# Two 16-head attentions with 8 features a head: scores in two 64-row strips on double-buffered banks, weighing and projection one tile later

### Which function is being tuned?

```python
def _L2_xattn_ref(x, y, wq, bq, wk, bk, wv, bv, wo, bo):
    q = (x @ wq + bq).reshape(B, SQ, 16, 8)
    k = (y @ wk + bk).reshape(B, SKV, 16, 8)
    v = (y @ wv + bv).reshape(B, SKV, 16, 8)
    scores = jnp.einsum('bqhd,bkhd->bhqk', q, k) / jnp.sqrt(8)
    attn = jax.nn.softmax(scores, axis=-1)
    out = jnp.einsum('bhqk,bkhd->bqhd', attn, v).reshape(B, SQ, 128)
    return out @ wo + bo

def mla(xn, ...):                      # in _L2_ffn_ref
    kk = jnp.concatenate([k, k_rope], axis=-1)     # 4 plain and 4 rotary features a head
    qq = jnp.concatenate([q, q_rope], axis=-1)
    scores = jnp.einsum('bqhd,bkhd->bhqk', qq, kk) * scale
    scores = jnp.where(causal, scores, finfo.min)
    probs = jax.nn.softmax(scores, axis=-1)
    y = jnp.einsum('bhqk,bkhd->bqhd', probs, v).reshape(B, S, 128)
    return y @ W_o
```

### What was edited?

Scores: only 8 copies of the keys are made, all on GpSimd; copy a keeps the features of head a in rows 0 to 63 and of head a+8 in rows 64 to 127. A product reads 64 rows (a strip) and gives the scores of 8 heads; still four products of 512 columns a tile, two strips times two items, the strips in different banks. The scores have two pairs of banks, the turned probabilities one bank and the weighed values one bank. The probabilities are turned in two parts of four with a copy each into a double-buffered tile. Maximum and difference are one instruction a tile each. In a slot TensorE's order is: turn the first half of t, turn the heads of t-2, scores of t+2, turn the second half of t, weigh t-1, project t-2. In the latent attention the plain and rotary features of a head are placed side by side.

```diff
@@ -98,8 +98,8 @@
         self.even_words, self.odd_words = 4096 + 256, 8704 + 256
         self.even = sb("even", [P, self.even_words])
         self.odd = sb("odd", [P, self.odd_words])
-        self.ps = [ctx.enter_context(nc.psum_tensor(f"bank{2 * i}_{2 * i + 1}", [P, 2, 512], F32))
-                   for i in range(3)]
+        self.banks = ctx.enter_context(nc.psum_tensor("bank0_5", [P, 6, 512], F32))
+        self.ps = [self.banks[:, 2 * i:2 * i + 2, :] for i in range(3)]
         self.r6 = ctx.enter_context(nc.psum_tensor("bank6", [P, 512], F32))
...
@@ -2207,6 +2207,8 @@
 PAIR = 18
 VCOLS = H // 2 * PAIR
+STRIP, STRIPS = 64, 2
+IN_STRIP = H // STRIPS
...
@@ -2257,17 +2263,21 @@
             return Signals.new(nc, f"{tag}_{name}")
         queries = [sb(f"queries{i}", [D, P]) for i in range(2)]
-        keys = [sb(f"keys{i}", [D, H, P]) for i in range(2)]
+        keys = [sb(f"keys{i}", [D, IN_STRIP, P]) for i in range(2)]
         values = [sb(f"values{i}", [P, 2, VCOLS]) for i in range(2)]
         prob = [sb(f"prob{i}", [P, H, SEQ]) for i in range(2)]
-        probT = sb("probT", [P, H // 2, P])
+        probT = [sb(f"probT{i}", [P, H // 2, P]) for i in range(2)]
         top = [sb(f"top{i}", [P, H]) for i in range(2)]
         share = [sb(f"share{i}", [P, H]) for i in range(2)]
         heads = [sb(f"heads{i}", [P, D]) for i in range(2)]
         headsT = sb("headsT", [D, P])
-        S, T, O = k.ps
+        S = [k.banks[:, i * STRIPS:(i + 1) * STRIPS, :] for i in range(2)]
+        T, O = k.banks[:, 4, :], k.banks[:, 5, 0:VCOLS]
+        turned_heads, update_rows = k.r6[:, 0:P], k.r7[:, 0:D]
         queries_ready, values_ready = sem("queries_ready"), sem("values_ready")
-        own0_ready, own1_ready = sem("own0_ready"), sem("own1_ready")
+        own_ready = sem("own_ready")
         scored, top_ready, shifted = sem("scored"), sem("top_ready"), sem("shifted")
         exp_ready, turned, probT_ready = sem("exp_ready"), sem("turned"), sem("probT_ready")
         weighed, share_ready, heads_ready = sem("weighed"), sem("share_ready"), sem("heads_ready")
@@ -2275,135 +2285,140 @@
         projected, updated, stats_done = sem("projected"), sem("updated"), sem("stats_done")
         block = ctx.enter_context(nc.Block())
         AHEAD = 2
-        def own(eng, u, s, hs, ready):
-            after(eng, scored, 2 * u - 2)
-            kt = nw.k[:, bass.ds(u * P, P)].rearrange("p (a n) -> p a n", a=1).to_broadcast(
-                [P, hs.stop - hs.start, P])
-            eng.tensor_tensor(keys[s % 2][:, hs, :], kt, spread(nw.own[:, hs], P), ALU.mult).then_inc(ready, 1)
         @block.sync
         def _(sp):
             load_next(sp)
         @block.tensor
         def _(pe):
+            def inputs_ready(u):
+                pe.wait_ge(queries_ready, u + 1)
+                pe.wait_ge(own_ready, u + 1)
+                after(pe, shifted, u - 1)
             def scores(u, s):
-                pe.wait_ge(queries_ready, u + 1)
-                pe.wait_ge(own0_ready, u + 1)
-                pe.wait_ge(own1_ready, u + 1)
-                for j in range(2):
-                    after(pe, shifted, 2 * u - 1 + j)
-                    if mask is not None:
-                        pe.matmul(S[:, j, :], k.identb[:, :], mask, start=True, stop=True)
-                    for b in range(2):
-                        rows = slice(b * SEQ, (b + 1) * SEQ)
-                        last = pe.matmul(S[rows, j, :], queries[s % 2][:, rows],
-                                         keys[s % 2][:, 8 * j:8 * j + 8, rows], start=mask is None,
-                                         stop=True, skip_group_check=mask is not None)
-                    last.then_inc(scored, 1)
-            def turn(t, s):
-                pe.wait_ge(exp_ready, t + 1)
-                after(pe, probT_ready, t)
-                for p in range(H // 2):
-                    last = pe.transpose(T[:, p // 4, (p % 4) * P:(p % 4 + 1) * P],
+                if mask is not None:
+                    for r in range(STRIPS):
+                        pe.matmul(S[s % 2][:, r, :], k.identb[:, :], mask, start=True, stop=True)
+                for b in range(2):
+                    items = slice(b * SEQ, (b + 1) * SEQ)
+                    for r in range(STRIPS):
+                        strip = slice(r * STRIP, (r + 1) * STRIP)
+                        last = pe.matmul(S[s % 2][items, r, :], queries[s % 2][strip, items],
+                                         keys[s % 2][strip, :, items], start=mask is None, stop=True,
+                                         skip_group_check=mask is not None)
+                last.then_inc(scored, 1)
+            def turn(t, s, part):
+                if part == 0:
+                    pe.wait_ge(exp_ready, t + 1)
+                after(pe, probT_ready, 2 * t + part)
+                for p in range(4 * part, 4 * part + 4):
+                    last = pe.transpose(T[:, (p % 4) * P:(p % 4 + 1) * P],
                                         prob[s % 2][:, 2 * p:2 * p + 2, :].rearrange("p h k -> p (h k)"),
                                         k.ident[:, :])
                 last.then_inc(turned, 1)
             def weigh(t, s):
-                pe.wait_ge(probT_ready, t + 1)
+                pe.wait_ge(probT_ready, 2 * t + 2)
                 pe.wait_ge(values_ready, t + 1)
-                after(pe, heads_ready, t - 1)
+                after(pe, heads_ready, t)
                 for p in range(H // 2):
                     for b in range(2):
                         rows = slice(b * SEQ, (b + 1) * SEQ)
-                        last = pe.matmul(O[rows, s % 2, p * PAIR:(p + 1) * PAIR], probT[:, p, rows],
+                        last = pe.matmul(O[rows, p * PAIR:(p + 1) * PAIR], probT[s % 2][:, p, rows],
                                          values[s % 2][:, b, p * PAIR:(p + 1) * PAIR], start=True, stop=True)
                 last.then_inc(weighed, 1)
             def turn_heads(t, s):
                 pe.wait_ge(heads_ready, t + 1)
                 after(pe, headsT_ready, t)
-                pe.transpose(k.r7[:, 0:P], heads[s % 2][:, :], k.ident[:, :]).then_inc(heads_turned, 1)
+                pe.transpose(turned_heads, heads[s % 2][:, :], k.ident[:, :]).then_inc(heads_turned, 1)
             def project(t):
                 pe.wait_ge(headsT_ready, t + 1)
                 after(pe, updated, t)
-                pe.matmul(k.r6[:, 0:D], headsT[:, :], wo, start=True, stop=True).then_inc(projected, 1)
+                pe.matmul(update_rows, headsT[:, :], wo, start=True, stop=True).then_inc(projected, 1)
             for u in range(AHEAD):
+                inputs_ready(u)
                 scores(u, u)
             def slot(t, s):
-                turn(t, s)
+                turn(t, s, 0)
+                if not is_last(t, AHEAD):
+                    inputs_ready(t + AHEAD)
+                if started(t, 2):
+                    turn_heads(t - 2, (s + 2) % 4)
                 if not is_last(t, AHEAD):
                     scores(t + AHEAD, (s + AHEAD) % 4)
-                before = not (isinstance(t, int) and t == 0)
-                if before:
-                    turn_heads(t - 1, (s + 3) % 4)
-                weigh(t, s)
-                if before:
-                    project(t - 1)
+                turn(t, s, 1)
+                if started(t, 1):
+                    weigh(t - 1, (s + 3) % 4)
+                if started(t, 2):
+                    project(t - 2)
             over_tiles(pe, slot)
+            turn_heads(TILES - 2, 2)
+            weigh(TILES - 1, 3)
+            project(TILES - 2)
             turn_heads(TILES - 1, 3)
             project(TILES - 1)
         @block.scalar
         def _(act):
             def exp(u, s):
-                act.wait_ge(shifted, 2 * u + 2)
+                act.wait_ge(shifted, u + 1)
                 act.activation(prob[s % 2][:, :, :], prob[s % 2][:, :, :], ACT.Exp, scale=scale).then_inc(
                     exp_ready, 1)
-            def copy_values(u, s):
-                after(act, weighed, u - 1)
-                act.copy(values[s % 2][:, :, :], nw.v[:, bass.ds(u * 2, 2), :]).then_inc(values_ready, 1)
-            for u in range(AHEAD):
-                copy_values(u, u)
-            exp(0, 0)
+            def copy_probT(t, s, part):
+                act.wait_ge(turned, 2 * t + part + 1)
+                if part == 0:
+                    after(act, weighed, t - 1)
+                act.copy(probT[s % 2][:, 4 * part:4 * part + 4, :], T.rearrange("p (c q) -> p c q", q=P)).then_inc(
+                    probT_ready, 1)
+            def copy_values(t, s):
+                after(act, weighed, t - 1)
+                act.copy(values[s % 2][:, :, :], nw.v[:, bass.ds(t * 2, 2), :]).then_inc(values_ready, 1)
             def copy_headsT(t):
                 act.wait_ge(heads_turned, t + 1)
                 after(act, projected, t)
```

(101 more changed lines are left out.)

### What does the profiler show before the change?

How to read it: one execution, slowest core, us unless ns; L and a number is a source line. 1 busy time by engine, 2 the same in 40 slices (tenths; PEclk the granted TensorE clock), 3 DMA queues, 4 the chain that set the end, 5 groups by cost and what they waited for, 6 DMA issues and landing times. The chain is left out here.

```text
span 2154.3 us, 44217 instructions
## 1 busy us (share of the span) xinstructions
PE 1808.5 (84%) x16191; PEld 1195.4 (55%) x16192; DVE 1336.1 (62%) x2840; ACT 759.2 (35%) x1190; POOL 548.4 (25%) x567
## 2 busy tenths in 40 slices
PE   5999999979367587899499996999799999992495
PEld 4566666643235375466254554888466666651264
DVE  4555565543777835699766885777556565553255
ACT  2333333332464542256213554222233333331121
POOL 1112212100013122466146550000212112123443
PEclk9999999999559687899798998999799999996798
DMA  7000000000000000100001000000200000005113
GB/s 184 2 2 0 0 0 0 1 20 0 11 1 1 6 0 1 33 1 0 3 9 29 0 0 1 1 0 0 79 2 1 0 0 0 0 1 113 46 47 108
DMA packets 54129, 37.91 MB, mean 18 GB/s; under 512 B 11570, under 2 KB 50708, under 8 KB 53908
## 3 DMA queue, kind: packets, MB, share of 16 engines
q1 hardware_dynamic: 51732, 31.92, 6.2%
q0 software_dynamic: 2304, 4.74, 0.7%
HBM read 27.17 MB, written 9.47 MB: 17 GB/s over the span
## 5 line engine op out<-in xcount | busy, mean ns | idle before, releaser
L346 POOL TENSOR_TENSOR l0x_prob<-l0x_prob,l0x_share 128x1024 f32<-128x1024 f32 x32 | 60.8, 1901 | 324.7 <-DVE l0x_share L341 324.7
L346 POOL TENSOR_TENSOR l3x_prob<-l3x_prob,l3x_share 128x1024 f32<-128x1024 f32 x32 | 60.8, 1901 | 323.4 <-DVE l3x_share L341 323.4
L909 PE MATMUL bank<-l2f_xnT,odd 128*128 (+1 forms) x512 | 134.8, 387 | 0.6 <-DVEq L2794 0.6
L485 PE MATMUL bank<-l0x_xnT,l0x_m 128*96 128x256 f32 x512 | 125.8, 398 | 2.2 <-ACT l0x_qh L495 2.2
L485 PE MATMUL bank<-l3x_xnT,l3x_m 128*96 128x256 f32 x512 | 125.3, 396 | 2.2 <-ACT l3x_qh L495 2.2
L285 PE MATMUL bank<-l0x_w,l0x_keys 128*64 128x512 f32 x512 | 123.3, 602 | 3.6 <-ACT l0x_values L293 3.6
L285 PE MATMUL bank<-l3x_w,l3x_keys 128*64 128x512 f32 x512 | 122.5, 599 | 3.6 <-ACT l3x_values L293 3.6
L485 PEld LDWEIGHTS bank<-l0x_xnT,l0x_m 128*96 128x96 f32 x512 | 77.3, 165 | 60.9 <-issue 23.8
L485 PEld LDWEIGHTS bank<-l3x_xnT,l3x_m 128*96 128x96 f32 x512 | 77.3, 165 | 60.8 <-issue 23.8
L2284 POOL TENSOR_TENSOR l2xa_keys<-l2x_k_all,l2x_own 128x1536 f32<-128x1536 f32 x32 | 88.5, 2766 | 79.1 <-PE bank L2302 44.5
L2284 POOL TENSOR_TENSOR mlaa_keys<-mla_k_all,mla_own 128x1536 f32<-128x1536 f32 x32 | 88.5, 2766 | 66.6 <-PE bank L2302 66.3
(11 more groups left out here) (458 smaller groups left out, 4213.7 us busy)
## 6 DMA issues: line engine op xcount, KB each, us to landing
odd<-in_L_ffn_w SPq DMA_DIRECT2D x2, 1408.0 KB, 8.4
expert_rows<-l3f_blank SPq DMA_DIRECT2D x1, 2580.0 KB, 21.7
l3f_rows<-expert_rows SPq DMA_DIRECT2D x40, 64.5 KB, 1.8
odd<-in_L_ffn_W SPq DMA_DIRECT2D x10, 256.0 KB, 5.8
x<-in_x SPq DMA_DIRECT2D x4, 512.0 KB, 7.9
odd<-in_L_ffn_W SPq DMA_DIRECT2D x1, 2048.0 KB, 9.3
spare<-in_L_ffn_b SPq DMA_DIRECT2D x1, 2048.0 KB, 7.2
l3f_blank<-expert_results SPq DMA_DIRECT2D x4, 512.0 KB, 6.1
```

Source lines behind the costliest of these rows:

```text
L346: pool.tensor_tensor(a.prob[s % 2][:, :, :], a.prob[s % 2][:, :, :], a.share[s % 2][:, :].rearrange("p (h a) -> p h a", a=1).to_broadcast( ...
L485: last = pe.matmul(bank[0:C, e * GT:(e + 1) * GT], f.m[:, 8 * hh + 2 * j + e, :], a.xnT[g][:, :], start=True, stop=True)
L909: last = pe.matmul(out, self.up[:, e, c * P:(c + 1) * P], moving, start=True, stop=True)
```

### How fast was the old version?

| what | value |
|---|---|
| time, median of 3 runs | 2156.44 us (2152.1 to 2156.82) |
| the profiled execution's span | 2154.3 us |
| first attention's loop (l2xa): window 886 to 1050 us; a tile in the middle | 4.46 us |
| second attention's loop (mlaa): window 1128 to 1312 us; a tile in the middle | 5.15 us |
| busy from 906 to 1030 us (124 us): TensorE, VectorE, ScalarE, GpSimd | 124.0, 114.1, 74.5, 83.3 us |
| busy from 1143 to 1290 us (147 us): the same | 145.0, 117.5, 74.0, 85.6 us |
| granted TensorE clock in these two windows | 1.00, 0.98 |
| TensorE in a tile of the first loop, from start to next start: turn, scores, turn heads, weigh, project | 0.96, 1.87, 0.26, 1.04, 0.33 us |
| key masking: GpSimd 128x1536, VectorE 128x512, GpSimd 128x1024 of another line (L346) | 2.75, 0.71, 1.90 us each |

### What did the forecast say?

A ring of waits between VectorE and TensorE was taken to bound both loops: about 5 us lost in the first, nothing in the second, some 3 back at the starts, about 1 lost at each end; 2158 us, range 2138 to 2195.

### Did it help?

The edit hardly moved the run time (+0.22%).

| what | before | after |
|---|---|---|
| time, median of 9 runs each | 2154.63 us (2149.28 to 2156.82) | 2157.47 us (2155.79 to 2162.18) |
| ratio, with its 95% interval | | 1.0022 (1.0012 to 1.0033) |
| the profiled execution's span | 2154.3 us | 2154.9 us |
| first loop: a tile, mean of 31 from first to last heads | 4.38 us | 4.61 us |
| second loop: the same | 5.01 us | 5.00 us |

The change is 0.2% slower: practically nothing. The means of 31 tiles include the first and last slots, which are shorter than those in the middle; they come from the first and last start of the heads' line, 902.9 to 1045.9 and 1150.5 to 1305.6 us after, 906.7 to 1042.4 and 1153.0 to 1308.4 us before.

What follows compares the result with a forecast made beforehand.

Steps and rivals of the forecast that it cites:

- That a ring would set the pace: Both loops: turning heads t-2 ahead of scores t+2 closes a loop of waits through VectorE's divide and softmax t+1.
- The ring's length in the first loop: One turn from signal and maximum through divide, heads and turning to the scores: 4.6 us, above TensorE's own 3.8.
- Maximum to difference: VectorE's softmax: the maximum and its step to the subtraction, taken as 1.25 us.
- the heads' end to the turning's start: Signal from VectorE's heads to their turning on TensorE, taken as 0.06 us.
- five passes in turn: TensorE's scores: if a pass of one strip overlaps one of the other, five of eight remain, about 1.27 us.
- How strips overlap: Score products: before, eight passes of some 0.21 us and the drain, 1.94 us; with strips, passes of different strips may overlap.
- The second loop unchanged at 5.15 us: Second loop: two mask products, some 0.53 us, stand inside the ring, so 5.15 us a tile and nothing lost.
- the 0.26 us of the first loop: TensorE's step from turning the heads to the next scores, taken as 0.26 us.
- Beginnings and ends: Two first key maskings shorter by 0.9 us at each start give some 3 back; later weighing costs about 1 each end.
- scores that overlap in full: Case that all four strips overlap in full: 0.2 us a tile less, about 2147 us.
- Strips without any overlap: Strongest slower case: 1.94 us of scores in the ring, 5.3 and 5.8 us a tile, about 2200 us.
- TensorE's own 3.8 us a tile: Case that the ring has unseen slack: TensorE's work sets the pace, about 2105 us.

### Why was the prediction right?

The main cause, measured: the change makes the work of TensorE, VectorE and GpSimd smaller (ScalarE's stays about the same), and at the same time it ties VectorE and TensorE into a ring, a loop of waits, that is about as long as TensorE's work on a tile was before: 4.72 us where a tile took 4.46 in the first attention's loop, 5.15 us as before in the second's. TensorE's new order turns the heads of tile t-2 ahead of the scores of t+2; those heads come from a divide that VectorE does behind the whole softmax of t+1. With the turning moved behind the scores (the waits for the scores' inputs then stand ahead of the first turning of probabilities), and the same work on every engine, the kernel took 2105.4 us in place of 2157.5. That is the gain that the change lost.

- **That a ring would set the pace** (scores, maximum, difference, reciprocal, heads, turning, scores): right. The changed kernel's trace shows VectorE waiting 1.0 us a tile for the scores, and TensorE 0.95 us for the heads; moving the turning shrank the time by 52 us; and the same added reciprocal made a tile of the first loop 0.08 us longer ahead of the heads (2164.0 us in all) and no longer behind them (2158.5 us).
- **The ring's length in the first loop**, forecast 4.6 us: measured 4.72 on average over four neighbouring tiles, 4.75 in the one that was read. Two terms were too small. Maximum to difference is 1.36 us and not 1.25, and the heads' end to the turning's start is about 0.25 us and not 0.06: that 0.06 had been read behind the loop, where the waits are on constants, and the loop has it longer. One was too large: the scores, forecast 1.27 us from five passes in turn, take 1.09. The errors came to 0.3 up and 0.2 down, so that the sum came nearer than its terms.
- **How strips overlap**: the forecast took the eight passes of before to run one after another, some 0.21 us each, and with strips let neighbours in the program overlap, so that five passes' time remains. Both are wrong. Before, the passes start in pairs, the four pairs 0.48, 0.43 and 0.43 us apart. After, all eight weight loads end 0.21 us after the scores begin, four passes run at once and the other four follow 0.48 us later. Reversing which products are neighbours left the time at 2156.3 us. The Trainium skill, TensorEngine Tiling (Array Packing), Key Properties, says that different tiles can load weights and multiply in parallel; the trace agrees, with those eight loads in 0.21 us. Its section Theoretical Speedup gives up to two times for a dimension of 64 or less; here scores to the next instruction went from 1.87 us to 1.02, a factor of 1.8.
- **The second loop unchanged at 5.15 us**: right, with the mask products' 0.53 us in the ring (1212.70 to 1213.23 us). Here, too, errors cancel: the first mask product starts 0.13 us after the turning of the heads (1212.57 to 1212.70), for which the forecast had the 0.26 us of the first loop.
- **Beginnings and ends**: forecast 3 us back from two shorter first key maskings. Measured were 3.2 and 6.3 us less from the first key masking to the first heads. More than the masking got shorter there: the clock is granted at 0.50, its lower level of 1.2 GHz, while the second set of scores runs (889.1 to 891.2 us), and that set takes 1.98 us, where one at the same level took 3.68 before the change (889.0 to 892.7 us).
- **The sum in all**: near by luck in part. The forecast was 5 us lost in the first loop, nothing in the second, 3 gained at the beginnings and about 1 lost at each end, which from 2156 adds up to about 2160 us rather than the 2158 it names. In the profiles the first loop lost 7.3 us from first to last heads, the second gained 0.3, the beginnings gained 9.5, and the rest lost 1.2. The ring is shown; that these four came out near nothing is not something that the forecast had worked out.
- **The other cases**: for scores that overlap in full, 0.2 us shorter, the forecast named 2147 us. The scores did come out that short, and the time did not fall, because the two other terms were longer by more. Strips without any overlap, named at 2200 us, are out with 1.09 us of scores. That TensorE's own 3.8 us a tile would give about 2105 us if the ring had slack was in the forecast as what the ring takes away; the kernel with the turning behind the scores reached 2105.4, with a mean tile of 3.95 and 4.12 us in the two loops. The chances did not follow the forecast: it named practically no change, and gave that the least of three, 0.25.

What stays open is where the last 0.1 to 0.3% sit. In the profiles the touched part is 441.1 us against 442.4 and 442.8 before, and the part behind it, which has the same work, is 828.9 against 826.4 and 828.3; profiles of single executions scatter by about as much as the 2.8 us by which the medians differ.

The strips and what goes with them were worth 1.8%: the kernel before with strips, smaller key masking and single maximum and difference, but its old order and single buffers, took 2113.7 us. So the later weighing and the double-buffered banks, in the order in which they were put, cost 44 us, and moving one instruction in TensorE's program gave back 52.

### What carries over to other kernels?

Pipelining a step one tile later helps only if the instruction that waits for it does not stand ahead of the work that the other engine needs next. Before changing an in-order program, follow each wait back through the program order of the other engine, add up the loop that this closes, and compare it with the busiest engine's work. Where two engines both show idle time and name each other as the releaser, look for the instruction that closes the ring and move it behind what starts the other engine.

### What did the runs show of the hardware?

- Four 64x64 products of 512 fp32 columns, eight passes, ran as two groups of four that start 0.48 us apart, 1.09 us with the drain; in 128x64 tiles the same eight passes ran as four groups of two, 0.48, 0.43 and 0.43 us apart, 1.94 us with the drain. Program order among the four made no difference (2156.3 us against 2157.5, scores 1.09 us in both). At a granted clock of 0.50 the same scores took 1.98 us.
- From the end of VectorE's heads to the weight load of their turning on TensorE it took about 0.25 us in the loop, where five semaphores are waited for ahead of the turning, and 0.05 to 0.06 us behind the loop for the same instruction (VectorE's heads end at 1305.94 us and the weight load of the turning starts at 1305.99). In the kernel with strips in the old order, with three waits ahead of it in its loop, the same step from the difference to the last turning took 0.11 us (955.24 to 955.35). Whether the number of waits or their register values make the difference was not tried.
- From the maximum to the difference it took 1.36 us in the loop of the changed kernel, and 1.26 ahead of its loop (888.36 to 889.62 us) and in the loop of the kernel with strips in the old order (952.75 to 954.01). The cause was not tried.
- A 0.25 us reciprocal put between two dependent VectorE instructions lengthened the chain by 0.07 us only.
